# Summing the probabilities on VectorE in two halves per key tile, one behind each exponential

## The diff under test

The sum of a key tile's probabilities becomes two operations of 128 x 1024. Each waits for its own exponential, adds to its half of `p_sum`, and raises `p_summed`, which now counts two for each use of a tile. A half waits for the same half of the step before. ScalarE waits for the matching half ahead of each of its two exponentials, where it waited for the whole ahead of both. In VectorE's queue both halves stand where the one sum stood; `k_lo`, `c_lo` and `add_outputs` keep their places.

```diff
--- before.py
+++ after.py
@@ -434,8 +434,8 @@
 
             def exps(n, step):
                 wait_reuse(act, p_used[step % PR], turn(n, step) - 1)
-                wait_reuse(act, p_summed[step % PR], turn(n, step) - 1)
                 for pair in range(2):
+                    wait_reuse(act, p_summed[step % PR], 2 * (turn(n, step) - 1) - 1 + pair)
                     r, before = slot(n, step, pair)
                     act.wait_ge(s_ready[r], before + 1)
                     nc.scalar.activation(p[step % PR][:, pair * 2 * NQ:(pair + 1) * 2 * NQ], s[r][:, :], ACT.Exp,
@@ -470,14 +470,16 @@
             def add_probabilities(n, step):
 
                 g, t = step // KT, step % KT
-                sums = p_sum[:, g * (HG * NQ):(g + 1) * (HG * NQ)]
-                dve.wait_ge(p_ready[step % PR], exped(n, step, 1))
-                if n == 0 and t == 0:
-                    nc.vector.tensor_copy(sums, p[step % PR][:, :]).then_inc(p_summed[step % PR], 1)
-                else:
-                    if t > 0:
-                        dve.wait_ge(p_summed[(step - 1) % PR], turn(n, step - 1))
-                    nc.vector.tensor_tensor(sums, sums, p[step % PR][:, :], ALU.add).then_inc(p_summed[step % PR], 1)
+                for pair in range(2):
+                    heads = slice(pair * 2 * NQ, (pair + 1) * 2 * NQ)
+                    sums = p_sum[:, g * (HG * NQ) + pair * 2 * NQ:g * (HG * NQ) + (pair + 1) * 2 * NQ]
+                    dve.wait_ge(p_ready[step % PR], exped(n, step, pair))
+                    if n == 0 and t == 0:
+                        nc.vector.tensor_copy(sums, p[step % PR][:, heads]).then_inc(p_summed[step % PR], 1)
+                    else:
+                        if t > 0:
+                            dve.wait_ge(p_summed[(step - 1) % PR], 2 * (turn(n, step - 1) - 1) + pair + 1)
+                        nc.vector.tensor_tensor(sums, sums, p[step % PR][:, heads], ALU.add).then_inc(p_summed[step % PR], 1)
 
             def add_outputs(n, g):
```

## What the kernel has to compute

```
q = layernorm(x) @ wq.T + bq            # 512 x 512, 16 heads of 32
k = ctx @ wk.T + bk ; v = ctx @ wv.T + bv   # 8192 x 512
attn = softmax(q k^T / sqrt(32))        # per head, 512 x 8192
x = x + (attn v) @ wo.T + bo
x = x + self_attention(layernorm(x))
x = x + experts(layernorm(x))           # top 2 of 8
```

## Baseline

| | |
|---|---|
| median of 3 runs | 1360.14 us (1357.79 to 1361.93) |
| the profiled execution | 1360.24 us |
| its span in the profile | 1356.3 us |
| TensorE busy | 94% of the span |
| VectorE busy | 72% |
| ScalarE busy | 59% |

### Profiler output for the unedited kernel

How to read it: one execution, slowest core, us unless ns; L and a number is a source line. 1 busy time by engine, 2 the same in 40 slices (tenths; PEclk the granted TensorE clock), 3 DMA queues, 4 the chain that set the end, 5 groups by cost and what they waited for, 6 DMA issues and landing times. The chain is left out here.

```text
span 1356.3 us, 22311 instructions
## 1 busy us (share of the span) xinstructions
PE 1279.8 (94%) x9274; PEld 794.3 (59%) x9274; DVE 982.4 (72%) x847; ACT 806.5 (59%) x950; POOL 50.2 (4%) x56
## 2 busy tenths in 40 slices
PE   5999999999999999999999999877789999999994
PEld 4655555555555555555555555324678788778872
DVE  6478888888887888888887887758446666667662
ACT  4577776776776777767767766642233545445550
POOL 0000000000000000000000000001020110001110
PEclk9999999999999999999999999988857999999997
DMA  4010000100101001001010000305425767666731
GB/s 163 24 63 1 32 16 17 32 1 32 32 1 32 32 1 32 25 8 32 1 32 32 2 1 1 110 0 166 164 87 178 232 209 253 234 216 217 242 97 43
DMA packets 52825, 104.98 MB, mean 77 GB/s; under 512 B 4232, under 2 KB 4360, under 8 KB 52720
## 3 DMA queue, kind: packets, MB, share of 16 engines
q1 hardware_dynamic: 49392, 96.26, 20.9%
q0 software_dynamic: 3344, 7.47, 2.3%
HBM read 95.25 MB, written 9.52 MB: 77 GB/s over the span
## 5 line engine op out<-in xcount | busy, mean ns | idle before, releaser
L480 DVE TENSOR_TENSOR p_sum<-p_sum,as_p 128x2048 f32<-128x2048 f32 x252 | 577.2, 2291 | 157.2 <-ACT as_p L441 156.7
L441 ACT ACTIVATE as_p<-as_s 128x1024 f32<-128x1024 f32 x512 | 496.1, 1022 | 132.4 <-PE as_s L371 132.4
L386 PE MATMUL as_o<-as_p,as_v 128*32 128x512 f32 x2048 | 251.5, 608 | 8.1 <-DVE o_acc L488 8.1
L371 PEld LDWEIGHTS as_s<-as_q_hi,as_k_hi 32*128 32x128 f32 x1024 | 49.6, 183 | 162.6 <-issue 150.0
L371 PE MATMUL as_s<-as_q_hi,as_k_hi 32*128 32x512 f32 x1024 | 130.3, 498 | 3.8 <-ACT as_p L441 3.1
L386 PEld LDWEIGHTS as_o<-as_p,as_v 128*32 128x32 f32 x2048 | 53.3, 110 | 132.8 <-issue 123.0
L1100 ACT ACTIVATE se_h<-se_hp,se_b_cur 128x160 f32<-128x160 f32 x128 | 43.2, 390 | 111.1 <-PE se_hp L1032 111.1
L371 PE MATMUL as_s<-as_q_lo,as_k_hi 32*128 32x512 f32 x1024 | 104.7, 394 | 0.0
L371 PE MATMUL as_s<-as_q_hi,as_k_lo 32*128 32x512 f32 x1024 | 104.4, 393 | 0.0
L1087 ACT ACTIVATE se_wi_hi<-ei_wi 128x2048 fp32r<-128x2048 f32 x32 | 61.1, 1909 | 58.3 <-DVE se_b_cur L1146 58.1
L1032 PEld LDWEIGHTS se_hp<-se_xg_hi,se_wi_hi 128*128 128x128 f32 x512 | 70.8, 200 | 27.9 <-issue 22.0
(11 more groups left out here) (232 smaller groups left out, 1618.4 us busy)
## 6 DMA issues: line engine op xcount, KB each, us to landing
ei_wi<-w_in SPq DMA_DIRECT2D x32, 1024.0 KB, 7.5
ei_wo<-w_out SPq DMA_DIRECT2D x32, 1024.0 KB, 5.5
as_c<-ctx_t SPq DMA_DIRECT2D x16, 1024.0 KB, 5.2
slots_scratch<-sa_blank POOLq DMA_DIRECT2D x1, 2605.0 KB, 18.7
pq_w<-xw_in SPq DMA_DIRECT2D x1, 2048.0 KB, 11.6
se_tokens<-slots_scratch SPq DMA_DIRECT2D x7, 256.0 KB, 5.4
x_sb<-x SPq DMA_DIRECT2D x4, 256.0 KB, 3.5
pq_wq<-xw_in SPq DMA_DIRECT2D x1, 1024.0 KB, 6.6
```

The costliest lines, as they stand in the source:

```text
L371: last = nc.tensor.matmul(s[r][:, j % 2 * NQ:(j % 2 + 1) * NQ], keys[rows, g, t * P:(t + 1) * P], queries[rows, g, :], start=(part == 0), ...
L386: last = nc.tensor.matmul(o[j * D:(j + 1) * D, :], v[b][:, t, feats], p[step % PR][:, j * NQ:(j + 1) * NQ], start=(t == 0), stop=(t == KT ...
L441: nc.scalar.activation(p[step % PR][:, pair * 2 * NQ:(pair + 1) * 2 * NQ], s[r][:, :], ACT.Exp, scale=SCALE).then_inc(p_ready[step % PR], 1)
L480: nc.vector.tensor_tensor(sums, sums, p[step % PR][:, :], ALU.add).then_inc(p_summed[step % PR], 1)
```

## Expected

TensorE was taken to set the pace in the stream, with waits for VectorE's `o_acc` only in the last chunk. From 1360.24 us, 3.4 of latency and 1.7 of clock were subtracted, giving 1355.1 us, range 1350.5 to 1360.5.

## On the chip

About level: a run takes 0.37% less time than it did.

| | before | after |
|---|---|---|
| median (7 runs each) | 1360.04 us (1357.79 to 1361.93) | 1354.57 us (1353.81 to 1357.16) |
| ratio, 95% interval | | 0.9963 (0.9951 to 0.9974) |
| the profiled execution, its span | 1360.24, 1356.3 us | 1353.82, 1349.9 us |
| last `o_acc` of the stream starts | 903.21 us | 894.00 us |
| from there to the end of the span | 453.1 us | 455.9 us |

The change makes the kernel 0.37% faster, 5 us (3.5 to 6.7 by the interval). Run again beside other kernels it gave 0.9973 (0.9960 to 0.9986), so the gain is near the bound of 0.3% and hardly above it.

What follows compares the result with a forecast made beforehand.

Steps and rivals of the forecast that it cites:

- TensorE sets the pace in the stream, so nothing changes there: In the stream over the context, TensorE's 6.65 us per double hides VectorE's added work: 0 change.
- Where VectorE's share of the stretch from 200 to 300 us goes: In the stream, VectorE busy about 86 to 88 in that 100 us stretch, from 82.49 before.
- A half takes 1.22 us and starts 1.14 behind the one ahead: VectorE's 128x1024 adds: about 1.22 us by a line through two known sizes, 1.14 us from start to start.
- The stalls shrink to 1.4, 1.9, 1.9: In the last chunk, TensorE's three waits for `o_acc` fall from 2.27, 2.93, 2.93 us to 1.4, 1.9, 1.9.
- The latency gives 3.4 us: Last chunk: `o_acc` earlier by 0.85, 0.97 and 0.97 us at the three stalls and 0.61 at the end, sum 3.4.
- The clock gives back a third of 5.4, 1.7 us: Last chunk: shorter stalls return some of TensorE's clock; 1.7 us taken by judgement between 0 and 5.4.
- What is won passes through to the end: Behind the last chunk: the next stage starts behind a barrier on all engines, so the gain should reach the end.
- rival 5: Self-attention and start of the experts: the clock's low stretch grows; 15 us longer makes it 4.1 us slower, 1364; chance 0.07.
- rival 2: Last chunk: the clock stays as low and as long as before, only 3.4 us won, 1356.8 us; chance 0.27.
- the likeliest case: Last chunk: earlier `o_acc` with some or all of the clock back, 1355.1 us (1350.9 to 1356); chance 0.50.

## Afterwards

### Why the prediction was right, and where a term was off

The time came out at 1354.57 us, forecast 1355.1. That an earlier `o_acc` in the last chunk makes the gain is right and shown; the clock's part of it is not what was forecast, and that the sum came so near is partly luck. By its steps:

- *TensorE sets the pace in the stream, so nothing changes there.* Right: 6.65 us per double before and after, and halves in all but the last chunk gave 1.0001.
- *Where VectorE's share of the stretch from 200 to 300 us goes.* Forecast 86 to 88, measured 85.85: a trifle under, since overlapping starts are counted once.
- *A half takes 1.22 us and starts 1.14 behind the one ahead.* Right: 1220 ns, six in 6.90 us, which is (6.90 - 1.22)/5 = 1.14. What the extra instructions cost VectorE was put at 38 us; that is right for durations added up, but its busy time grew by 26 us (982.4 to 1008.5), and where sums follow each other without a gap two halves take 2.27 us and a whole dependent sum 2.33. The Trainium skill, Perfetto Trace Analysis, on optimizing Scalar/DVE operations, says that the overhead which a profile shows beside the data is about twice what keeps the engine busy, as the half spent on acknowledging the write overlaps with the next instruction. Here a half ends 0.08 us after the next has started, out of 148 ns, so the trace agrees. The same section of the Trainium skill says that where VectorE isn't saturated but makes bubbles on another engine, splitting its instructions may let work end sooner. In the last chunk of before VectorE is busy 24.47 of the 35.21 us from 868.00 to 903.21, and the first stall went from 2.27 to 1.43 us, so the trace agrees with that too.
- *The stalls shrink to 1.4, 1.9, 1.9.* Right: 1.43, 1.96, 1.96.
- *The latency gives 3.4 us.* About right. Counted from the exponentials of the step ahead of it, `o_acc` starts 3.33 us behind them at the first place instead of 4.18, 3.37 instead of 4.34 at the second (872.63 to 876.00; 876.53 to 880.87), about the same 0.97 less at the third, and 3.33 instead of 4.18 at the end: 0.85 + 0.97 + 0.97 + 0.85 = 3.6 us. Two readings inside this term were off. At the first place `k_lo` was to hold VectorE until the first half; it starts at 861.72 now, ahead of the exponentials, and the half waits 0.57 us for the exponential, at the same 1.05 us behind its start. At the end TensorE's outputs were to come last and leave 0.61; with the clock up they are over at 893.72, and the second half is the last, so it is 0.85.
- The same from the other side: the last chunk became 7.34 us shorter. The clock's share follows from the kernel that fills the stalls: 17.1 us low cost 4.8 us; the 3.4 us that are left low in the changed kernel cost about 1.2 (from 876.00 to 887.85 is 11.85 us with the fall, from 865.31 to 876.00 it is 10.69 without one). So between these two executions the clock gave 3.6 and the latency 3.7.
- *The clock gives back a third of 5.4, 1.7 us.* This is the term that was mis-sized: 3.6 of 4.8 us came back in the chunk of the profiled execution. The judgement leaned on one stall of 1.92 us with a fall behind it. That stall stands in all twelve profiles, 1.91 to 1.92 us long, with a fall behind it in nine and none in three (the first of the changed kernel, halves in the last chunk only, and the first of halves with `add_outputs` moved); the two stalls of 1.96 us in the changed kernel had both outcomes within one execution. The stall of 3.03 us in halves in all but the last chunk had no fall behind it either. So the length of a stall alone didn't decide it.
- *What is won passes through to the end.* Not in full: the part behind took 2.8 us more in the profile, with 6.5 us more at the lower clock. The forecast saw the place (rival 5) and had its price about right, half a microsecond for one at the lower clock, but took it only for a case that eats the gain or more, at 0.07. Low time behind the chunk was 86.3 to 100.6 us over all profiles, also 93.4 and 100.6 for one and the same kernel. It tracks the part's length (86.3 us with 452.4, 92.6 with 455.7, 97.2 with 457.9, though 100.6 with 457.4), so the clock is most of what differs there.

Single profiles scatter too much to say how much of the clock's 3.6 us is kept, but every execution has its span and its mean granted clock on record, and twice what the clock lacks to 1, times the span, is its low time. On average that was 106.3 us in 24 executions of the kernel before and 106.5 in 17 others, and 105.0 in both series of the changed kernel, 7 and 12. The averages hold to a microsecond or two, as executions of one kernel scatter by 3 to 7 us. So over the whole execution some 1.4 us of low time went, worth about 0.7 us by the half, though the profiled chunks differ by 13.7. Either the rest came back behind the chunk, as it did in the profiles, or the chunk of before is seldom as low as in its profile, as with halves in all but the last chunk; which of the two counts for more isn't shown. The spans are 1355.4 and 1354.8 us before and 1350.9 and 1351.3 after, 3.5 to 4.5 us less, and most of that is the latency. For the whole execution rival 2, the clock as low as before, thus came nearer than the 1.7 us of the likeliest case. The low time can go: with `add_outputs` one place earlier and whole sums the average was 92.8 and 94.7 us. Why the low time goes in one kernel and not in the other stays open.

The too small term for the chunk and the missing loss behind it had opposite signs, and so the sum was nearer than its parts. By the second measurement of the changed kernel (0.9973), the gain is 3.7 us, between the forecast and rival 2.

Not tried: whole sums without the wait on their predecessor, since nothing else would order the two writes of `p_sum`, and any change behind the last chunk.

### What to carry to other kernels

When an engine that is not the bound is made finer or faster, look for the places where the bound engine does wait for it, here three in 1356 us; the gain is there and nowhere else, and it can be had by changing those places alone. Then ask first whether the instruction that is waited for can move ahead in its queue: that was worth twice the finer pieces and needs none of them. Count a stall on TensorE with what the clock does behind it, but treat that part as a range, since the same stall had both outcomes, and what is won can be lost again in the next stage: over many executions the changed kernel has hardly less low time than the one before. Judge it by the low time of many executions and not by that of one profile.

### What the runs showed of the hardware that was not expected

- Splitting a 128x2048 add of VectorE into two costs it nothing in its queue when each whole one depends on the one before: 9.28 us for four whole ones, 9.16 us for eight halves, though a half's duration is 1220 ns and a whole's 2291.
- Behind the same stall of 1.92 us near the stream's start TensorE's clock fell in nine profiled executions and stayed up in three, and behind one of 3.03 us it stayed up.
- Ten unread matmuls in each of three stalls, 2.6 us each, kept the clock up and made the last chunk 4.8 us shorter; the median span moved by 0.5 us.
- The changed kernel has 3.4 us at the lower clock in its last chunk instead of 17.1, and 105.0 us in the whole execution instead of 106.3.
